# Reordering the tail of each image: token copies, first row transforms and evictions

## The edit

In ScalarE's program the token copies (`window`) of units 0 and 1 move from behind the projection loop into its rounds j = 5 and j = 7. The projection of unit 0 moves on PE from ahead of `forward(0)` to behind its first row transform `f1`, and on ScalarE the work that reads it moves to behind the first eviction of `y`. The query copies of unit 1 move from behind its keys to behind the eviction of `y` at g = 3. `plan_section` lists the jobs in the new order.

```diff
@@ plan_section, fwd
                     if g < 4:
                         job("f1", 4 * hf + g, act_y, 4 * hf + g + 1, nxt)
+                    if nxt and g == 0:
+                        job("qkv", 0, dve_v, 1, 1)
@@ plan_section, end
             if layer0:
-                job("qkv", 0, dve_v, 1, 1)
                 fwd(0, 1)
@@ tensor, forward
                             last.then_inc(pe_f1.sem, 1)
+                        if nxt and g == 0:
+                            project(0, img, 1)
@@ tensor, end of the program
                 if layer0:
-                    project(0, n, 1)
                     forward(0, n, 1)
@@ scalar, forward
                             act(y[:, g % 2, :], slots.get("f1", g, nxt)[:, :], ACT.Copy).then_inc(act_y.sem, 1)
+                        if nxt and g == 0:
+                            queries_values(0, img, 1)
+                            keys(0, img, 1)
+                            queries(0, img)
+                        if nxt and g == 3:
+                            queries(1, img)
...
                         if nxt and g == 2:
                             queries_values(1, img, 1)
                             keys(1, img, 1)
-                            queries(1, img)
@@ scalar, end of the program
                     if layer0 and j >= 2:
                         rows(j - 2, n, 1)
+                    if layer0 and j in (5, 7):
+                        window(j // 2 - 2, n, 1)
                 if layer0:
-                    window(0, n, 1)
-                    window(1, n, 1)
-                    queries_values(0, n, 1)
-                    keys(0, n, 1)
-                    queries(0, n)
                     forward(0, n, 1)
```

## The computation

```python
x = x + conv3x3(quantise(gn(x)), sign(W)) + b                # layer 0
z = gn(x)
x1 = window_attention(z[..., :32], w_qkv, b_qkv, pos_emb)    # 8x8 windows, 4 heads
x2 = abs(irfft2(filter(rfft2(z[..., 32:], axes=(h, w)))))    # amplitude and phase, by channel
out = x + concat([x1, x2]) @ proj_w.T + proj_b
```

## Where the time went without the edit

| | before |
|---|---|
| median of 3 runs | 11709.56 us |
| lowest, highest | 11697.0, 11710.79 us |
| the profiled execution, its own time | 11702.29 us |
| its span in the profile | 11700.5 us |
| PE busy, share of the span | 85% |
| DVE, ACT, POOL busy | 67%, 60%, 27% |
| mean granted TensorE clock | 0.927 |

### Profiler output for the unedited kernel

How to read it: one execution, slowest core, us unless ns; L and a number is a source line. 1 busy time by engine, 2 the same in 40 slices (tenths; PEclk the granted TensorE clock), 3 DMA queues, 4 the chain that set the end, 5 groups by cost and what they waited for, 6 DMA issues and landing times.

```text
span 11700.5 us, 233139 instructions
## 1 busy us (share of the span) xinstructions
PE 9951.4 (85%) x92418; PEld 7890.9 (67%) x92418; DVE 7831.4 (67%) x11209; ACT 6977.5 (60%) x9665; POOL 3146.6 (27%) x1551
## 2 busy tenths in 40 slices
PE   5888888888888888888888888888888888888887
PEld 4666666666666666666666666666666666666666
DVE  5676676676666766667667676676676766766665
ACT  4556665566655666556666556665566655666555
POOL 1223222232222322223223222232232222322223
PEclk9999999999999999999999999999999999999998
DMA  2101111111111111110111101111011111111100
GB/s 43 35 21 23 36 36 35 22 22 36 37 35 28 15 36 36 36 34 14 31 36 36 36 20 24 36 36 36 21 23 36 37 35 25 18 36 36 36 21 21
DMA packets 1695782, 354.78 MB, mean 30 GB/s; under 512 B 1626000, under 2 KB 1629072, under 8 KB 1694608
## 3 DMA queue, kind: packets, MB, share of 16 engines
q1 hardware_dynamic: 1620880, 204.15, 11.4%
q10 hardware_dynamic: 73728, 134.25, 3.0%
HBM read 136.87 MB, written 134.22 MB: 23 GB/s over the span
## 4 chain that ended last, share of the span: by engine, by line
issue 38%; PE 27%; POOL 13%; DVE 12%; ACT 9%; ACTq 1%; SPq 0%; POOLq 0%; DMA 0%; DVEq 0%
POOL pr L1436 7%; PE large L725 6%; PE large L799 4%; DVE qm L1280 2%; PE large L716 2%; PE large L672 2%; PE large L656 2%; PE large L652 1%; DVE g L1323 1%; PE large L729 1%; ACT ks L937 1%; ACT qm L949 1%; PE large L581 1%; PE large L591 1%; PE small L696 1%
## 5 line engine op out<-in xcount | busy, mean ns | idle before, releaser
L1436 POOL TENSOR_TENSOR pr<-pr 128x1024 bf16<-128x1024 f32 x1024 | 2017.0, 1970 | 6381.3 <-ACT pr L1002 6361.2
L725 PE MATMUL large<-qm,ks 128*128 128x256 f32 x8192 | 2887.8, 454 | 105.9 <-issue 98.9
L1002 ACT ACTIVATE pr<-large 128x1024 f32<-128x1024 f32 x1024 | 1048.6, 1024 | 1224.2 <-PE large L729 1211.7
L1263 DVE TENSOR_REDUCE mx<-large 128x16 f32<-128x1024 f32 x1024 | 1206.5, 1220 | 597.2 <-PE large L672 584.6
L672 PE MATMUL large<-ks,qm 128*128 128x128 bf16 x8192 | 738.7, 259 | 963.0 <-ACT qm L949 567.1
L725 PEld LDWEIGHTS large<-qm,ks 128*128 128x128 f32 x8192 | 1437.4, 220 | 124.2 <-issue 123.8
L1280 DVE TENSOR_SCALAR qm<-qs,head 64x512 f32<-64x512 f32 x1024 | 928.5, 945 | 763.7 <-PE large L729 475.2
L729 PEld LDWEIGHTS large<-mt,pick 128*128 128x128 bf16 x8192 | 870.0, 106 | 733.6 <-issue 175.5
L672 PEld LDWEIGHTS large<-ks,qm 128*128 128x128 bf16 x8192 | 639.6, 116 | 996.2 <-issue 994.7
L729 PE MATMUL large<-mt,pick 128*128 128x128 bf16 x8192 | 1211.3, 233 | 0.0
L570 PE MATMUL large<-qp,conv_w 128*128 128x512 bf16 x4608 | 1042.5, 380 | 14.7 <-DVE qp L1184 14.7
(11 more groups left out here) (138 smaller groups left out, 19075.3 us busy)
## 6 DMA issues: line engine op xcount, KB each, us to landing
gfo<-x SPq DMA_DIRECT2D x512, 256.0 KB, 4.0
out<-planes ACTq DMA_DIRECT2D x512, 256.0 KB, 2.2
vt<-vs SPq DMA_DIRECT2D x2048, 32.0 KB, 2.9
qm<-pos_t SPq DMA_DIRECT2D x16, 64.0 KB
ks<-c_eye SPq DMA_DIRECT2D x16, 32.0 KB
xt<-L_conv_W SPq DMA_DIRECT2D x2, 144.0 KB
dft_h<-c_dft_h SPq DMA_DIRECT2D x1, 128.0 KB
inv_h<-c_inv_h SPq DMA_DIRECT2D x1, 128.0 KB
```

Source lines behind the costliest of these rows:

```text
L725: nc.tensor.matmul(o, ks[:, u % 2, 4 * s + a, :], qm[:, u % 2, 4 * s + a, :], start=True, stop=False)
L1002: act(pr[:, s, :, :], slots.get("st", 2 * u + s)[:, :].rearrange("p (a n) -> p a n", a=4), ACT.Exp)\
L1263: v.tensor_reduce(mx[:, u % 2, s * 16:(s + 1) * 16], slots.get("sm", 2 * u + s, nxt)[:, :].rearrange("p (n j) -> p n j", j=TOK), AX.X, ALU ...
L1436: eng.tensor_tensor(w.bitcast(bf16)[:, 0::2], w, w.bitcast(bf16)[:, 1::2], ALU.subtract)\
```

## Forecast, written ahead of the run

The PE-ScalarE chain was taken to bound the tail, run 32 times: 0.8-1.0 plus 1.6 us, together 2.5 a tail or 80 us, gives 11,630; about 11,690 if the clock falls; likeliest 11,645, range 11,605 to 11,705.

## On the chip

New time over old: 0.9976, so close to no change.

| | before | after |
|---|---|---|
| median, 20 runs each | 11696.38 us | 11673.03 us |
| lowest, highest | 11686.83, 11710.79 | 11642.39, 11699.94 |
| ratio to before, 95% interval | | 0.9976 [0.9969, 0.9983] |
| the profiled execution, its own time | 11702.29 us | 11682.45 us |
| its span | 11700.5 us | 11680.6 us |

What follows compares the result with a forecast made beforehand.

Steps and rivals of the forecast that it cites:

- The gain of a tail whose clock stays up: Tail of each image: earlier token copies and y evicted ahead of the query copies together save 2.5 us.
- The first term: Tail, token copies moved into the projection loop: the first transform begins 0.9 us sooner, counted as 0.8 to 1.0 us.
- The second term: End of the tail: with y evicted before the query copies, PE's 1.37 us wait closes, saving about 1.6 us.
- The clock: PE idle about 3 us before the first transform: TensorE's clock may fall, nearly even odds, giving about 11,690 us.
- What a fall costs: Tail with a fallen clock: a 1.8 us transform doubles, the projection slows, some 2 us of the 2.5 are given back.
- From the tail to the round: Whole kernel: 2.5 us saved per tail counts in full over 32 tails, 80 us, giving 11,630 us.

## Afterwards

### Why the prediction held, and where it was off

The forecast was 11,645 us in a range of 11,605 to 11,705, faster by over 0.2% at 0.72. The time was 11673.03 us, a ratio of 0.9976 [0.9969, 0.9983]: inside the range and faster, as forecast, though the interval lies on both sides of 0.2%. The gain was 23 us against 65 forecast. That the time came as near as 28 us is in part luck: the forecast started from a median of three runs, 11709.56 us, and over 20 runs the kernel before takes 11696.38 us. From there the same gain would have given some 11,632 us (an estimate).

**The main cause of the outcome is the stop that the new order leaves on TensorE, and the clock that falls behind it.** With the row transform ahead of unit 0's projection, PE has no work for 2.37 us between the last row transpose and the first transform. In 12 of 30 tails of the profiled execution the clock was near its lower level, 1.2 GHz, behind that stop (0.54 of full speed over 6.7 us in one of them), the first transform took 3.78 us in place of 1.99, and the tail ended at 55.6 us in place of 52.8. With 18 idle matmuls put into the stop, the rest unchanged, no tail's clock fell and the kernel took 11620.04 us, 53 us less; with unit 0's projection put back into the stop it took 11618.18 us. So with the stop filled the change brings some 77 us, and left open the stop takes back 53 of them. How this comes about is shown in part: in the profiled executions the changed kernel's round is 2.32 us longer than with the stop filled, and the tail, with its falls, accounts for 0.97 us of it. The other 1.35 us lie behind the tail, and their cause is open.

*The gain of a tail whose clock stays up: right in sum, not term by term.* The forecast was 0.8 to 1.0 us from the token copies and 1.6 us from evicting y ahead of the query copies, 2.5 us together. With the clock up in both kernels, the tail ended at 52.8 us in place of 55.3, which is 2.5. The first term was too small: the scores of unit 0 end 1.2 us earlier (44.35 against 45.52 us). The forecast had the second of the two token copies (j = 7) delay the last row copy by 0.5 us. The last output copy did start 0.5 us later (29.4 us into the tail in place of 28.9, means of 30 tails). But the DMA issue behind it, which took 1.47 us on average before the change, took 0.83 us in all 30 tails after it, and the last row copy started at 31.5 us in place of 31.7. In the tail near 4,100 us of the kernel before the issue was this one:

```profile
4123.72 1.55 ACTq L998 DMA_DIRECT2D out<-planes  x2
```

The second term was too large: the stretch from unit 1's projection to the end of its scores fell by 1.36 us (9.95 to 8.59), the wait of 1.37 us that closed, and with that part alone the kernel before took 11666.34 us. The forecast also pointed at the wrong row for it: the query copies at 4130.39 us are unit 0's, and unit 1's, which y waited for, stand at 4143.58 us; they take as long (1.34 and 1.33 us), so the sum did not suffer.

*The clock: foreseen, from too few rows.* The forecast gave a fall nearly even odds; 12 of 30 is close, and the stop that it put at about 3 us is 2.37 us. But it went by one tail, in which a stop of 2.81 us was followed by a fall and one of 2.14 us was not. Neither holds for the whole execution of the kernel before: behind the stop of 2.81 us the sixteen transposes ran at full speed in 8 of 31 cases (1.97 us in place of up to 3.48), and behind the stop of some 2.1 us in the tail the clock fell in 14 of 30. Here is one of these tails, by timeline and by windows, with a stop of 2.06 us:

```profile
3039.10 1.10 PE L656 MATMUL large<-w_v,pr 128*128 128x64 f32 x8 [2.06 <-ACT pr L915]
3040.05 5.36 PE L591 MATMUL large<-dft_h,gfo 128*128 128x256 f32 x16
```

```profile
3036.00:3040.00 4.00, 1.94 (x12) 1.11 (x11) 0.00 (x0) 1.97 (x4) 0.00 (x0) 1.00 0.36 135
3040.00:3044.00 4.00, 4.00 (x13) 3.23 (x13) 1.30 (x3) 3.67 (x7) 0.00 (x0) 0.57 0.00 0
```

The two transforms took 5.36 us where they take 3.67 with the clock up, and the end of such tails hardly moved (55.7 against 55.3 us): ScalarE copied unit 0's queries until 3043.95 us, and the first y had to wait for that.

```profile
3042.62 1.33 ACT L949 ACTIVATE qm<-qs,head 64x512 f32<-64x512 f32 x2
3043.98 1.02 ACT L862 ACTIVATE y<-large 128x1024 f32<-128x1024 f32 x1
```

The new order takes this cover away. The number of falls did not grow (14 and 12 of 30), but PE now computes the projection behind the slow transform, ScalarE waits for the transform and for the projection, and the lost time goes straight to the end of the tail.

*What a fall costs: mis-sized.* The forecast gave back some 2 us of the 2.5 us in a tail whose clock falls. The tail lost 2.8 us (55.6 against 52.8), and rounds with a fall in the tail were 3.4 us longer (363.2 against 359.8).

*From the tail to the round: the step that failed.* The sum carried the tail's gain whole into the time. In the profiled execution the tail's mean gain is 1.57 us (55.48 to 53.91), and that of the round 0.54 us (361.69 to 361.15), so 1.0 us of each round is given back behind the tail. Even the rounds whose tail kept its clock gained only 0.9 us (360.7 to 359.8) of their tail's 2.5. With the stop filled nothing was given back (tail 2.5, round 2.9 us). The mean granted clock went from 0.927 to 0.920 (0.929 with the stop filled), which over 361 us is 2.5 us of full clock a round, more than the falls in the tail make up: in the rest of the round it is 0.918 in place of 0.924. It is not that a fall in the tail brings later ones in its round: in the changed kernel the rest of the round had a mean clock of 0.915 where the tail had kept its clock and 0.921 where it had not, and took 307.0 and 307.6 us, against 306.2 before. So the cause of this loss stays open. One execution of each kernel was profiled, and no kernel here held the clock behind the tail alone.

The Trainium skill (TensorE: Matmul & The Clock Gate, Part 1) has the clock depend on how busy the engine has been, and warns that the number of slow matmuls differs from run to run of the same kernel. This trace shows such a difference within one execution: the same stop of 2.37 us was followed by a fall in 12 tails and not in 18.

### What to carry to other kernels

When an order is changed to start a critical chain sooner, look at what the old order had put into the engine's waiting time. With the token copies moved up, unit 0's projection no longer held up the first transform, and it was work that TensorE could do while it waited for ScalarE. Keep such work there, or put matmuls of no use there, if the engine's clock can fall: filling the stop was worth 53 us. And one tail of a timeline does not say whether a stop is harmless: count all rounds, and ask of each fall whether something else covered its cost.

### What the runs showed of the hardware

Stops of 2.06 and 2.37 us were followed by a fall of the clock in some rounds and not in others of one instruction stream; in the fallen tails of the changed kernel the first transform's eight matmuls took 3.78 us in place of 1.99. The runs of the changed kernel spread over 57.6 us, those of the kernel before over 24.0 (20 runs each), though both have such falls, 12 and 14 of 30; what widens the spread is not shown. A third thing is that the issue of the same two output DMAs took between 0.83 and 1.99 us on ScalarE within one tail of the changed kernel, so whether a copy put ahead of one holds up what follows hangs on that issue too. One of the long ones:

```profile
4109.28 1.99 ACTq L1005 DMA_DIRECT2D out<-planes  x2
```
